# Layer 1's attention prepares rows and softmax starts a round ahead, and layer 0's attention uses a ring of three PSUM banks

### What does this kernel compute?

```python
x = x + _L0_attn_ref(_layernorm(x), w_project, w_out)     # causal attention, 16 heads of 16
x = x + _L0_ffn_ref(_layernorm(x), router_w, router_b, expert_w, expert_b)
      # per token and output column: softmax over 8 experts, the two greatest kept, weighted sum
x = x + _L1_attn_ref(_layernorm(x), w_qkv, w_proj)
      # 16 query heads, 4 key/value heads of 128; the sequence is batch (4) here:
      # each of the 512 positions attends over the 4 entries of the first axis
x = x + _L1_ffn_ref(_layernorm(x), gate_W_packed, gate_scales, up_W_packed, up_scales,
                    down_W_packed, down_scales)            # 4-bit weights, gelu(gate) * up, down
```

### What does the change do?

Layer 0's attention: the ring has three banks (0, 1 and 7), and piece n waits for piece n-3. Turning the attention outputs back is now a piece of the ring ("den"), with the normalisation in VectorE's taking of it. The last two groups are arranged by hand, and the first router tile is started without a place of its own in the ring.

Mixture of experts: VectorE takes the next batch's statistics behind the weighted sum, and GpSimd does `from_middle` ahead of the other pieces.

Layer 1's attention: the transposed rows have two buffers, the second in the spare part of the expert weights' tile; a round's rows are normalised, turned and split beside the projection two rounds before its own, in banks 6 and 7. All four blocks' first softmax halves and exponentials stand beside the projection of the round before, with four buffers of the small tiles. Values are made in the order 2, 3, 0, 1. The loop over rounds is unrolled. The MLP's first statistics, reciprocal roots and turned rows are made in rounds 1 and 2; the gate and up products of its tiles 0 and 1 stand behind the last round's first two output chunks, and the MLP block starts with tile 2. The decoding of down units 2 and 3 stands between the two last additions, ahead of the second. One set of decoding buffers and semaphores serves both blocks, and two more down units are fetched ahead.

```diff
...
@@ -237,23 +238,37 @@
         b, p = ([], []) if first else (back, proj)
         work = (m[:2] + PREPARE[:2] + m[2:3] + PREPARE[2:4] + m[3:4] + b[:1] + PREPARE[4:] + m[4:5] + b[1:] + m[5:7]
                 + p[:1] + m[7:8] + p[1:] + m[8:])
-    return [
-        [("v", 0), ("v", 1), ("turn", 1)] + work,
+    w = [
+        [("v", 0), ("v", 1), ("turn", 1)] + work + ([("rT", 0), ("rT", 1)] if last else []),
         behind_turn(2, max_work(3)),
-        [("turn", 3), ("rT", 0), ("rT", 1)] if last else behind_turn(3, max_work(0)),
-        FIRST_TILE if last else behind_turn(0, max_work(1)),
+        behind_turn(3, max_work(0)),
+        behind_turn(0, max_work(1)),
     ]
-def in_group(work, den, projects):
-    cut = [0] + [round(len(work) * f) for f in (.1, .3, .4, .6, .7, .9, 1)]
-    w = [[("work", x) for x in work[a:b]] for a, b in zip(cut, cut[1:])]
-    at = 1 if projects else 2
-    w[at] = w[at] + [("norm", 0)] * den
-    return ([("score", 0)] + w[0] + [("score", 1)] + [("den", 0)] * den + w[1] + [("score", 2)] + w[2]
+    w = [with_den(g, x, 3 if g == 0 else 2) if g or not first else x for g, x in enumerate(w)]
+    return w[:2] + LAST_GROUPS if last else w
+LAST_GROUPS = [
+    [[("turn", 3)], [("den", 1), ("rt", 0)], [("tie", 0), ("rt", 1)], [("tie", 1)], [], [], []],
+    [[("den", 2)], [("rt", 2)], [("tie", 2), ("rt", 3)], [("tie", 3)], [], [], []],
+]
...
@@ -324,11 +339,13 @@
         s_st, s_exp, s_msk, s_pv = st.sem("scoreT"), st.sem("expd"), st.sem("masked"), st.sem("pv0")
         s_raw, s_den, s_rec, s_oT = st.sem("raw0"), st.sem("den0"), st.sem("rec0s"), st.sem("oT0")
         s_norm = st.sem("norm0")
-        s_xr, s_xrlo, s_mag0, s_lg0, s_ties = (st.sem(n) for n in ("xr0", "xrlo0", "mag0", "lg0s", "ties_made"))
-        MAXB, STB, PVB, SELB = (0, 1), (2, 4), 6, 7
...
@@ -609,16 +626,17 @@
                     return pe.transpose(out(P)[0:HG * G, :],
                                         mx[:, HG * g:HG * (g + 1), :].rearrange("p h j -> p (h j)"), ident[:, :])
-                def first_router(n, u, out):
+                def first_router(n, u, parity):
                     if u == 0:
                         pe.wait_ge(s_xr, 2 * KC)
                         pe.wait_ge(s_xrlo, KC)
-                        pe.wait_ge(s_next, NEXT * B)
-                        pe.wait_ge(s_b3, 96 * B)
                         pe.wait_ge(s_ties, 2 + E)
+                    pe.wait_ge(s_next, NEXT * (B if u == NU - 1 else B - 1))
+                    pe.wait_ge(s_b3, 96 * (B if u == NU - 1 else B - 1))
+                    pe.wait_ge(s_taken, n + 1 - NB0)
                     cols = slice(BANK * u, BANK * (u + 1))
-                    return products(pe, out(), ones4, lambda c: xr_hi[:, c, 0:P], lambda c: xr_lo[:, c, 0:P],
-                                    glob["rw_hi"], glob["rw_lo"], cols, glob["stage"][:, 0, cols])
+                    products(pe, bank(MAXB[parity]), ones4, lambda c: xr_hi[:, c, 0:P], lambda c: xr_lo[:, c, 0:P],
+                             glob["rw_hi"], glob["rw_lo"], cols, glob["stage"][:, 0, cols]).then_inc(s_rt0, 1)
                 def first_ties(u, out):
                     pe.wait_ge(s_mag0, u + 1)
...
@@ -677,12 +695,11 @@
                                        start=(kt == 0), stop=(kt == G - 1), skip_group_check=True)
                     mm.then_inc(s_pv, 1)
-                def queries_back(t):
+                def queries_back(t, out):
                     pe.wait_ge(s_raw, t + 1)
-                    reach(pe, s_norm, t)
                     for q in range(G):
-                        mm = pe.transpose(bank(SELB, P, P * q), o_raw[:, P * q:P * (q + 1)], ident[:, :])
-                    mm.then_inc(s_den, 1)
...
@@ -823,6 +839,16 @@
                         dve.wait_ge(s_work, n + 1)
                         ins = dve.tensor_copy(v[:, 2 * arg:2 * arg + 2, :, 0:HD0],
                                               src.rearrange("p (t h d) -> p t h d", t=2, d=HD0))
+                    elif kind == "den":
+                        dve.wait_ge(s_work, n + 1)
+                        t = t_next - 2
+                        o = src.rearrange("p (q h r) -> p q h r", q=G, r=HB)
+                        dve.reciprocal(rec[:, :, :], o[:, :, :, HD0]).then_inc(s_rec, 1)
+                        dve.wait_ge(s_rec, t + 1)
+                        heads = slice(HG * HD0 * arg, HG * HD0 * (arg + 1))
+                        ins = dve.tensor_tensor(
+                            o_norm[:, :, heads].rearrange("p q (h d) -> p q h d", d=HD0), o[:, :, :, 0:HD0],
...
@@ -1038,16 +1052,16 @@
                 def batch(b, first, last):
                     for t, n, after, _ in tiles(b, last):
+                        if after and t != 2:
+                            tile_low(n + 1, after[1])
+                        if after:
+                            from_middle(n + 1, after[1])
                         if t == 0 and not last:
                             rstd_ops(pool, mv, rstd, half, s_mv, s_rstd, b + 1, passed_pool)
-                        if after and t != 2:
-                            tile_low(n + 1, after[1])
                         if t == 1:
                             tile_low(n + 2, 3)
                         if last and t == 1:
                             next_root()
-                        if after:
-                            from_middle(n + 1, after[1])
...
@@ -1341,6 +1351,10 @@
                         if after and not (first and t == 0):
                             two_greatest(n + 1, after[1])
                         weigh(b, n, t)
+                        if t == 0 and not last:
+                            statistics(b + 1)
+                        if last and t == 1:
+                            next_statistics()
...
@@ -1370,16 +1384,22 @@
         stats, mv, rstd = (glob[n] for n in ("stats2", "mv2", "rstd2"))
         half = glob["half"][:, :].rearrange("p (g b) -> p g b", b=B)
         stats3, mv3, rstd3 = (glob[n] for n in ("stats3", "mv3", "rstd3"))
-        xn, xT_hi, xT_lo = (glob[n] for n in ("xn", "xT_hi", "xT_lo"))
+        xn = glob["xn"]
+        def spare(name):
+            a = glob[name][:, :, :].rearrange("p c n -> p (c n)")
+            return a[:, 4 * H1 * T8:4 * H1 * T8 + KC * S].rearrange("p (c t) -> p c t", c=KC)
...
+        s_stat3, s_mv3, s_rstd3 = st.sem("stat_mlp"), st.sem("mv_mlp"), st.sem("rstd_mlp")
         NM = KV * (HQ + 1)
         SMA, SMB = 5, 5
         TURNED, MASKED, PICKED, MAXED, SHIFTED = 1, 2, 3, 4, SMA
@@ -1426,11 +1445,13 @@
         def o_bank(o):
             return bank(4 + o).rearrange("p (n q) -> p n q", q=8)
-        def all_rounds(eng, round_):
-            round_(0, False)
-            with eng.Fori(1, G - 1) as g:
-                round_(g, False)
-            round_(G - 1, True)
+        def all_rounds(round_):
+            for g in range(G):
+                round_(g, g == G - 1)
+        def value_order(g):
+            return (2, 3, 0, 1) if g else (0, 1, 2, 3)
...
-                def round_(g, last):
+                for g in range(G):
                     unit_weights(pool, g)
-                all_rounds(pool, round_)
-                wait_alone(pool, s_mv3, 4, passed_pool)
-                pool.tensor_scalar(rstd3[:, :], mv3[:, :, 1], EPS, None, ALU.add).then_inc(s_rstd3, 1)
-                wait_alone(pool, s_rstd3, 1, passed_pool)
-                pool.tensor_tensor(rstd3[:, :], rstd3[:, :], half[:, 0, :], ALU.pow).then_inc(s_rstd3, 1)
+                    if g == 1:
...
                     pe.wait_ge(s_xn, 4 * g + 4)
-                    reach(pe, s_vev, NB * g)
+                    reach(pe, s_olo, NB * OC * (g - 1))
...
+                            tr = pe.transpose(bank(6 + c, P, P * b), xn[:, b, cols], ident[:, :])
                         tr.then_inc(s_tp, 1)
...
                             pe.wait_ge(s_sma, SMA * (NB * (g - 1) + QK_BANK[m]) + TURNED)
                         w = GROUP * (m // (HQ + 1)) + HD1 * (m % (HQ + 1))
                         three(bank(QK_BANK[m]),
                               [lambda c: wq_hi[:, c, w:w + P], lambda c: wq_lo[:, c, w:w + P]],
-                              [lambda c: xT_hi[:, c, :], lambda c: xT_lo[:, c, :]], KC).then_inc(s_qk, 1)
+                              [lambda c: xT_hi[g % 2][:, c, :], lambda c: xT_lo[g % 2][:, c, :]], KC).then_inc(s_qk, 1)
                 def values(g):
-                    reach(pe, s_res, 2 * g)
-                    for j in range(NB):
+                    for j in value_order(g):
+                        if j == 2:
...
+                def next_gate_up(m):
+                    pe.wait_ge(s_sma, SMA * (NB * (G - 1) + NB - 1) + TURNED)
+                    pe.wait_ge(dq.lo, 2)
+                    for k, name in enumerate(("gate", "up")):
+                        three(bank(2 * m + k), [lambda c: glob[f"{name}_hi"][:, c, P * m:P * (m + 1)],
```

(162 more changed lines are left out.)

122 lines of the change are left out of this document (60 added, 62 removed).

### Where does the old version spend its time?

One profiled execution on the slowest core, in us unless ns is written; L12 is line 12 of the kernel. 1 busy time (PEld: TensorE's weight loads), 2 busy tenths in 40 slices (PEclk: granted clock), 3 DMA queues, 4 the chain that ended last, 5 costly groups with the idle time before them and its releaser, 6 DMA issues. The chain is left out here.

```text
span 1228.9 us, 20311 instructions
## 1 busy us (share of the span) xinstructions
PE 1027.0 (84%) x6960; PEld 591.5 (48%) x6960; DVE 868.6 (71%) x1556; ACT 499.1 (41%) x972; POOL 297.4 (24%) x337
## 2 busy tenths in 40 slices
PE   3798888798778788788398898988968799999997
PEld 1344444445444454443144474654746355656564
DVE  4677666643999999999867628448382577777775
ACT  2144444354465564655344314223130244444443
POOL 3233334440423324323111302203143410000000
PEclk9699999898899898897698898898968899999999
DMA  6622121201001010010000100000010100000000
GB/s 168 107 71 87 53 88 52 70 2 43 1 1 43 1 43 0 0 44 0 5 14 10 27 2 18 19 1 26 9 31 22 35 1 18 1 18 0 1 17 18
DMA packets 37082, 35.79 MB, mean 29 GB/s; under 512 B 8584, under 2 KB 33416, under 8 KB 37008
## 3 DMA queue, kind: packets, MB, share of 16 engines
q1 hardware_dynamic: 35728, 33.79, 9.6%
q10 hardware_dynamic: 1280, 1.05, 0.7%
HBM read 27.28 MB, written 6.29 MB: 27 GB/s over the span
## 5 line engine op out<-in xcount | busy, mean ns | idle before, releaser
L857 DVE TENSOR_REDUCE bm<-ps 128x4 f32<-128x512 f32 x160 | 106.3, 685 | 42.0 <-PE ps L586 31.9
L766 ACT ACTIVATE pt<-ps 128x1024 f32<-128x1024 f32 (+1 forms) x96 | 82.7, 881 | 84.3 <-PE ps L661 83.0
L1968 ACT ACTIVATE g<-ps 128x512 f32<-128x512 f32 x64 | 38.2, 597 | 133.0 <-PE ps L1917 133.0
L582 PE MATMUL ps<-ks,qs 96*128 96x512 bf16 (+3 forms) x256 | 71.6, 326 | 23.3 <-DVE bm L857 10.0
L2018 DVE SCALAR_TENSOR_TENSOR g<-g,ps 128x512 f32<-128x512 f32 x64 | 43.9, 685 | 62.6 <-ACT g L1968 62.3
L1726 DVE TENSOR_TENSOR qk_lo<-ps,qk_hi 128x512 bf16<-128x512 f32 x80 | 54.8, 684 | 42.9 <-ACT qk_hi L1618 36.5
L1495 PE MATMUL ps<-xT_hi,wq_hi 128*128 128x512 bf16 x160 | 68.6, 429 | 15.8 <-DVEq L1757 8.8
L155 POOL TENSOR_TENSOR mag_gu<-stage 128x512 f32<-128x512 fp8e4 x20 | 22.0, 1099 | 238.3 <-DVE stage L142 238.3
L1618 ACT ACTIVATE qk_hi<-ps 128x512 bf16<-128x512 f32 x80 | 47.8, 598 | 74.5 <-PE ps L1495 74.4
L1495 PE MATMUL ps<-wp_hi,oT_hi 128*128 128x256 bf16 x256 | 71.2, 278 | 4.9 <-DVE oT_lo L1719 4.9
L530 POOL TENSOR_SCALAR_AFFINE_SELECT pt<-pt 128x256 f32<-128x256 f32 (+1 forms) x96 | 46.1, 483 | 118.7 <-ACT pt L766 118.3
(11 more groups left out here) (254 smaller groups left out, 2816.1 us busy)
## 6 DMA issues: line engine op xcount, KB each, us to landing
qs<-scratch_q SPq DMA_DIRECT2D x64, 64.0 KB, 2.6
ks<-scratch_k SPq DMA_DIRECT2D x48, 64.0 KB, 2.5
q_next<-in_w_qkv SPq DMA_DIRECT2D x4, 768.0 KB, 4.6
X<-in_x SPq DMA_DIRECT2D x4, 512.0 KB, 7.0
w_next<-in_router_w SPq DMA_DIRECT2D x4, 512.0 KB, 4.1
w_next<-in_expert_w SPq DMA_DIRECT2D x4, 512.0 KB, 5.0
p_next<-in_w_proj SPq DMA_DIRECT2D x4, 512.0 KB, 5.5
out<-X SPq DMA_DIRECT2D x8, 256.0 KB, 2.3
```

What stands on the lines that cost most here:

```text
L582: pe.matmul(ps[:, o + P * i:o + P * (i + w)], qs[0:SHIFT, h, P * j:P * (j + 1)], ks[0:SHIFT, h, P * k0:P * (k0 + w)], start=(i == 0), stop ...
L766: act.activation(pt[kt][:, heads[0]:heads[-1] + 1, :], src, ACT.Exp).then_inc(s_exp, 1)
L857: ins = dve.tensor_reduce(bm[:, 2 * g + i // 5, 4 * (i % 5):4 * (i % 5) + 4], src.rearrange("p (k q) -> p k q", k=4), AX_X, ALU.max)
```

### How fast was the old version?

| | us |
|---|---|
| median of three runs | 1227.91 |
| the profiled execution's own time | 1230.62 |
| span of its profile | 1228.9 |
| TensorE busy in the span | 1027.0 (84%) |
| VectorE busy | 868.6 (71%) |
| ScalarE busy | 499.1 (41%) |
| GpSimd busy | 297.4 (24%) |
| mean granted TensorE clock | 0.918 of full |

### What happened to the run time?

Run time went down by 3.1%.

The changed kernel took 1191.26 us (median of four runs, 1189.47 to 1194.26) against 1227.81 us for the kernel before on the same chip: a ratio of 0.9694, 95% interval 0.9665 to 0.9723, or 3.1% faster. The span of the profiled execution went from 1228.9 to 1192.5 us. First, the page of the kernel after: the span, then busy time, share and instructions of three engines.

A forecast was written before the change was run, and what follows sets the result against it. TensorE was taken to set the order in layer 1, other engines costing time only where it idles or runs at the lower clock; VectorE bounds the mixture. 9 + 6 + 8 + 4 = 27 us gave 1201 us, between 1186 and 1216.

The forecast's parts named there:

- The seam: Start of layer 1's MLP: decoding two down units ahead of the second projection half hides nearly all of a 10.6 us wait; 9 us.
- The last round and the MLP's first batch: Layer 1: two tiles' gate and up products fill TensorE's gaps, half the softmax beginnings leave VectorE's chain; 6 us.
- the higher clock: Last round of layer 1's attention: TensorE's clock, 0.72 before, rises; part of 6 us, not sized alone.
- The three earlier rounds: Layer 1's attention: softmax beginnings move to the projection stretch, waits on output splits and rows shrink, with some clock; 8 us.
- Layer 0: Its attention: a third bank removes perhaps half of 10.0 us of waits on row maxima, normalisation gives some back; 4 us.
- The mixture of experts: The stage between the two attentions: stays bound by VectorE; nothing counted.
- The other side: Layer 0's attention: normalisation in the ring stalls TensorE in 16 groups, 45 us, ending about 1250 us; slower given 0.05.

### Why the change was worth more than forecast

The forecast was 1201 us; 1191.26 us was measured, inside its range, with 36.6 us saved where 27 were counted. Two causes carry more than half of the measured gain, and they are about equal. The first is layer 0's attention in its new arrangement around a ring of three banks: 10.4 us in the profile, and with that part of the program put back alone the kernel took 1202.55 us, 11.3 more. The second is the seam into the MLP, where the decoding of two down units now runs ahead of the last projection half: 8.3 us in the profile, and with that alone put back 1202.71 us, 11.4 more. The forecast counted 4 us for the first and 9 for the second, so layer 0 is the main reason why the gain was larger than forecast.

- **The seam, counted at 9 us.** Near in size, and the cause was the one named: the decoding of two down units and GpSimd's work on them stood behind the last addition. The wait ahead of the MLP's first product fell from 10.6 to 2.3 us. GpSimd could not scale down unit 2 until VectorE had decoded it behind the last addition; it stood idle for 12.52 us there. With only the place of that decoding put back, the wait was 12.5 us and the kernel took 1202.71.
- **The last round and the MLP's first batch, counted at 6 us.** Right in kind, too small: round 3 gave 4.0 us and the MLP 5.2. The gate and up products of the MLP's first two tiles run free in the last round's gaps; with them moved back the round's first part stayed at 27.3 us and the MLP took 3.2 more. The other 2.0 us of the MLP are not placed. What shortened the round was VectorE's shorter chain: with the softmax beginnings of blocks 2 and 3 put back, its first part took 31.2 us. One reason of this step was wrong: the forecast counted on the higher clock, and it gained nothing there. Without the tiles it was 0.70, with them 0.85, and the stretch was as long.
- **The three earlier rounds, counted at 8 us.** The size was near (6.2), but that was luck, since the cause was not the one named. The forecast said that VectorE's work moved from a crowded stretch to an idle one, and that waits on the output splits would shrink with it. With the softmax beginnings put back, rounds 1 and 2 took 52.4 and 53.2 us to their projection, as in the changed kernel (52.3 and 52.9). In round 1 the waits on the output splits were 2.9 us before and 4.0 after. The clock, from which the forecast took some, was 0.88 before and 0.87 after. What went are three waits at the round's head, on the copied values (0.8), the split rows (1.8) and the addition (0.8), and the turning of the next rows (eight products, 1.1 us), which now stands beside the projection without making it longer (24.9 and 24.8 us). Together that is more than the 3.5 us by which the stretch shrank, as the waits on the output splits grew. So the rows prepared ahead are the likely cause; they were not put back alone. Round 0 gained nothing (57.4 us before, 58.4 after): a wait of 1.2 us on the split rows and one of 3.3 us on the split query and key tiles stand in it after the change. That its next rows are prepared behind its own softmax beginnings would explain them and was not tried.
- **Layer 0, counted at 4 us.** This is the step that failed by size. The forecast said: "A third bank removes perhaps half, and putting the normalisation in the ring gives some back". Both terms are several times larger. The new arrangement, with the normalisation in the ring, is 16 us slower in layer 0 than the old one when it has only two banks; the third bank then saves 26, and 10 to 11 remain. The forecast took 10.0 us, the shown waits on the row maxima, as the price of the two banks, and that is not the price. In three batches of the new arrangement two banks cost 22.8 us more than three, of which only 7.7 are shown as waits. The rest is TensorE's *busy* time, 14.1 us for the same work, some 5 of it by the lower clock (0.94 for 0.97, an estimate from these rows). The same shows without a change of clock: in one batch of 422 products at 1.00 before and after, the time fell by 3.8 us, of which 1.6 came out of the busy time (52.47 to 50.83). A hand-off can hide there because a product is shown longer than the time to the next one's start. In layer 0 of the kernel before (start, length, instruction):

```profile
93.35 0.33 PE L582 MATMUL ps<-ks,qs 96*128 96x384 bf16 x1
93.52 0.22 PE L586 MATMUL ps<-maskneg,identb 128*128 128x128 bf16 x1
93.57 0.22 PE L582 MATMUL ps<-ks,qs 96*128 96x128 bf16 x1
```

The first is shown 0.33 us long and the next starts after 0.17, so a next start that came 0.1 us later would leave no gap. The Trainium skill, in "Perfetto Trace Analysis", section "Per-instruction lifecycle: what the profiler-reported window actually captures", says that TensorE's reported end is estimated from the size of the instruction and not observed; ends that overlap the next start in these rows fit that.
- **The mixture of experts, counted at nothing.** It gave 2.7 us. The stage took about 312.5 us in every kernel with the new order of VectorE's and GpSimd's pieces, also in the one with the old layer 0, and 315.5 before.
- **The other side, 1250 us.** The forecast feared that the normalisation in the ring would stall TensorE in each of layer 0's 16 groups, 45 us in all. With only the third bank taken away the kernel took 1217.66 us, 26 more than the changed one, so the new arrangement does stall a ring of two banks, by less than that. With the third bank the loss did not come.

### What carries over to other kernels?

The waits that the profile showed on TensorE were only a part of what a short ring of banks cost here, 7.7 of 22.8 us. Compare the time of a whole batch with the same products instead, and try the next bank before putting more pieces into the ring. Read which engine ends a stretch before counting on an easier load or a higher clock: the products of two tiles, put into the gaps of a round that VectorE sets, cost nothing there and took 3.2 us off the next stage, while five microseconds of work taken off VectorE in a round where TensorE is busy for 46 of 52 us saved nothing. The wait at the seam between two blocks had its cause two engines back: TensorE waited for GpSimd's work, and GpSimd had itself been waiting for VectorE's decoding.

### What did the runs show that was not expected?

VectorE's subtraction of two tiles in the mixture, the same 128x2048 each time, depends on what GpSimd does beside it. One of them in the kernel before, with GpSimd's long instruction (start, length, instruction):

```profile
327.93 4.56 POOL L1026 TENSOR_TENSOR wt<-lg,mid 128x2048 f32<-128x2048 f32 x1
329.23 5.42 DVE L1271 TENSOR_TENSOR far<-lg,m 128x2048 f32<-128x2048 f32 x1
```

GpSimd's instruction ends at 332.49 us and the subtraction 2.16 us later, about as long as it takes alone (2.28). So it is with all nine of the sixteen that start while GpSimd has at least 0.7 us to go: each ends 2.14 to 2.16 us after GpSimd does. The other seven take 2.28 or 2.29 us. Once VectorE came first (at 307.31), and then GpSimd's instruction took 6.46 us instead of the 4.5 to 4.6 of the others. The groups in the kernel before (line, engine, operation, tiles, count, busy us, mean ns, idle before):

```profile
L1271 DVE TENSOR_TENSOR far<-first_lg,m 128x2048 f32<-128x2048 f32 x8 | 27.4, 3425 | 0.6
L1271 DVE TENSOR_TENSOR far<-lg,m 128x2048 f32<-128x2048 f32 x8 | 23.7, 2958 | 0.7
```

The same two groups in the kernel after, where GpSimd's long piece goes ahead of the reciprocal roots and VectorE's statistics stand behind the weighted sum:

```profile
L1285 DVE TENSOR_TENSOR far<-lg,m 128x2048 f32<-128x2048 f32 x8 | 22.7, 2832 | 0.4
L1285 DVE TENSOR_TENSOR far<-first_lg,m 128x2048 f32<-128x2048 f32 x8 | 20.6, 2571 | 0.6
```

Single ones took 2.28 to 5.57 us before and 2.26 to 4.36 after, and the two groups lost 7.8 us together, as much as VectorE's busy time in this stage (300.1 to 292.3 us); GpSimd's small pieces grew for it, the reciprocal root's power from a mean of 1.53 to 2.96 us. The Trainium skill, in "SBUF — State Buffer", section "SBUF: two separate sides", says that VectorE with two inputs in SBUF and a GpSimd instruction that reads SBUF share a pair of ports which one of them holds for its whole instruction while the other waits; the nine ends 2.14 to 2.16 us behind GpSimd's agree with it. The stage shrank by only 2.7 us of these 7.8. VectorE's idle time in it grew from 15.4 to 20.5 us, and 3.7 of that are new waits for GpSimd's reciprocal roots.

The clock did count in the last projection, which keeps TensorE busy throughout. With the softmax beginnings of blocks 2 and 3 put back it ran at 1.00 and took 21.1 us, in the changed kernel at 0.89 and 23.7, for the same 192 products (23.7 x 0.89 is 21.1). So that kernel lost 1.3 us in round 3 with its projection instead of the 3.9 of its first part. Why the clock was higher there was not tried.
